# Context products ahead of the scores in TensorE's attention units

**Profiler page.** One profiled execution on the slowest core, in us unless ns is written; L12 is line 12 of the kernel. 1 busy time (PEld: TensorE's weight loads), 2 busy tenths in 40 slices (PEclk: granted clock), 3 DMA queues, 4 the chain that ended last, 5 costly groups with the idle time before them and its releaser, 6 DMA issues. The chain is left out here.

```text
span 1044.9 us, 23278 instructions
## 1 busy us (share of the span) xinstructions
PE 855.5 (82%) x6326; PEld 562.0 (54%) x6326; DVE 722.9 (69%) x1891; ACT 647.1 (62%) x1306; POOL 609.4 (58%) x635
## 2 busy tenths in 40 slices
PE   2079999899899889789889889832099999899996
PEld 1024444444344444344444434421099999899996
DVE  2167888788788787698698698634157777577664
ACT  3368697687687687577677767511055566465563
POOL 2303466378668668558658747784255555465554
PEclk9569999999999999899989999955589999999999
DMA  5853304314413413404404401441443343333341
GB/s 166 218 117 81 82 22 106 77 36 120 110 36 107 123 32 109 126 24 117 125 1 119 125 1 39 123 148 38 114 131 102 101 111 89 92 104 106 98 113 31
DMA packets 82128, 97.14 MB, mean 93 GB/s; under 512 B 14640, under 2 KB 65467, under 8 KB 82001
## 3 DMA queue, kind: packets, MB, share of 16 engines
q1 hardware_dynamic: 71088, 72.19, 27.0%
q0 software_dynamic: 10048, 22.18, 6.5%
q10 hardware_dynamic: 864, 1.25, 0.4%
HBM read 40.90 MB, written 25.98 MB: 64 GB/s over the span
## 5 line engine op out<-in xcount | busy, mean ns | idle before, releaser
L651 DVE SCALAR_TENSOR_TENSOR probs<-ps_s,cap 128x1024 f32<-128x1024 f32 x256 | 304.5, 1216 | 70.5 <-PE ps_s L420 45.4
L506 ACT ACTIVATE probs<-probs 128x1024 f32<-128x1024 f32 x256 | 262.6, 1053 | 68.0 <-DVE probs L651 66.6
L1147 ACT ACTIVATE hidT<-ps_h,b_now 128x128 f32<-128x128 f32 x568 | 161.9, 368 | 111.9 <-PE ps_h L1107 88.0
L420 PE MATMUL ps_s<-q_stack,k_stack 128*128 128x512 f32 x512 | 168.8, 447 | 47.8 <-DMA k_stack<-ctx_n 27.9
L899 POOL TENSOR_TENSOR ctx_n<-ctx_n,prod 128x512 f32<-128x512 f32 x112 | 144.7, 1292 | 46.1 <-DVE prod L673 41.5
L1107 PE MATMUL ps_h<-xT,w_now 128*128 128x128 f32 x1136 | 152.7, 278 | 3.5 <-DVE xT L1166 3.5
L1117 PE MATMUL ps_y<-probs,hidT 128*128 x1136 | 151.6, 277 | 0.1
L1107 PEld LDWEIGHTS ps_h<-xT,w_now 128*128 128x128 f32 x1136 | 140.6, 195 | 3.7 <-DVE xT L1166 3.7
L439 PE MATMUL ps_d<-probs,place 128*32 128x512 f32 x1024 | 135.9, 603 | 7.1 <-ACT den_sb L518 7.1
L430 PE MATMUL ps_c<-probs,v_sb 128*32 128x512 f32 x1024 | 141.3, 625 | 0.1
L1117 PEld LDWEIGHTS ps_y<-probs,hidT 128*128 128x128 f32 x1136 | 139.1, 193 | 0.8 <-issue 0.6
(11 more groups left out here) (136 smaller groups left out, 1033.6 us busy)
## 6 DMA issues: line engine op xcount, KB each, us to landing
q_stack<-part SPq DMA_DIRECT2D x128, 128.0 KB
k_stack<-part SPq DMA_DIRECT2D x112, 128.0 KB
rows<-sorted_scratch SPq DMA_DIRECT2D x71, 129.0 KB, 2.1
rows<-sorted_scratch SPq DMA_DIRECT2D x71, 65.0 KB, 1.8
rows<-mid_scratch SPq DMA_DIRECT2D x71, 64.0 KB, 1.9
x_in<-x_dram SPq DMA_DIRECT2D x8, 512.0 KB, 4.1
x_res<-x_dram SPq DMA_DIRECT2D x8, 512.0 KB, 4.9
xy<-adjT_dram SPq DMA_DIRECT2D x6, 512.0 KB, 4.2
```

Source lines behind the costliest of these rows:

```text
L420: last = pe.matmul(ps_s[hp][:, n, :], k_stack[par][:, h, j * P:(j + 1) * P], q_stack[par][:, h, half * NQ:(half + 1) * NQ], start=True, st ...
L506: act.activation(buf, buf, ACT.Exp).then_inc(probs_ready, 1)
L651: dve.scalar_tensor_tensor(out=probs[:, u % RING, 2 * hp:2 * hp + 2, :], in0=ps_s[hp][:, :, :], scalar=-CLIP, in1=c, op0=ALU.max, op1=ALU. ...
L1147: act.activation(hidT[:, n % 2, m, :], ps_h[n % 2][m // 2][:, m % 2 * P:m % 2 * P + P], ACT.Gelu, bias=b1_now[:, n % 4, m:m + 1]).then_inc ...
```

**Old kernel.**

| | us |
|---|---|
| median of 3 runs (1050.54 to 1053.79) | 1051.54 |
| the profiled execution | 1046.65 |
| its span | 1044.9 |
| TensorE matmul busy | 855.5 (82%) |
| VectorE busy | 722.9 (69%) |
| ScalarE busy | 647.1 (62%) |
| GpSimd busy | 609.4 (58%) |

**Computes.**

```python
# attention, on the layer-normed x: 4 heads of 32, 8 chunks of 128 keys
scores = clip(q @ k / sqrt(32), -10, 10)        # per batch, head, query, chunk
scores = where(mask == 0, -10, scores)
attn = softmax(scores, axis=-1)                 # over the 128 keys of one chunk
ctx = sum over chunks of attn @ v               # each chunk has its own softmax
out = layernorm(ctx @ Wo.T + bo + x) * gamma + beta
# experts, on layernorm(x + out): the two best of 8, weighted by a softmax
out = sum over the two experts of w_e * (gelu(x @ W1[e] + b1[e]) @ W2[e] + b2[e])
```

**Patch.** In each unit of the loop, the context of two units ago is issued ahead of the two groups of scores instead of behind them. The denominators, transposes and pieces stay where they were, and so do all waits inside the helpers.

```diff
                 for s in range(UNITS):
                     bb, u = before(b, s, 2)
+                    if lagged(b, s, 2, first, tail):
+                        context(bb, par if s >= 2 else 1 - par, u)
                     if not tail:
                         scores(b, par, s, 0)
                     if not tail:
                         scores(b, par, s, 1)
-                    if lagged(b, s, 2, first, tail):
-                        context(bb, par if s >= 2 else 1 - par, u)
                     if lagged(b, s, 2, first, tail):
                         denominators(bb, u)
```

**Forecast.** TensorE was taken as the engine with least slack in the attention units. 5 us gained less 1 us more waiting for exp gave about 4 us off 1051.5, so 1047.5 us, 8 times in 10 between 1039 and 1055.

**After the run.** Run time went up by 3.8%.

The kernel became slower: 1090.18 us (median of 4 runs, 1086.88 to 1090.63) against 1051.04 us, a ratio of 1.0381 with a 95% interval of 1.0361 to 1.0402, so about 39 us. The profiled execution has a span of 1088.3 us against 1044.9. A lower clock is no part of that: the mean granted clock of TensorE was 0.930 after and 0.926 before.

A forecast was written before the change was run, and what follows sets the result against it.

The forecast's parts named there:

- The order of these four does not change the amount of work; the change can only move waits.: In attention units on TensorE, reordering scores, context, denominators and transposes was to leave the work equal and only move waits.
- The scores' waits for VectorE to clip their bank: On TensorE, 17 waits, 14.8 us in all; about 11 us was to leave its queue, 5 us counted at the end.
- The first should fall and the second rise by about as much, with no net effect: ScalarE's waits, 95.3 us for the context and 66.6 us for the clip, were to shift by about equal amounts.
- The way to a slower time that was named: Four units of each of eight batches wait 0.3 us for exp, 10 us more, giving 1058 us; slower had chance 0.2.

**Why the prediction was wrong.**

The change was forecast to save about 4 us, to 1047.5 us; it cost 39 us, 3.8%. The main cause has two parts of about equal size. First, TensorE crosses twice as often between column tiles (context and denominators) and the whole array (everything else). With the context as one matmul over the whole array, of one head in place of four, the added crossings are gone, and the change costs 1.86% in place of 3.81%, so the crossings are about 20 us; in the old order that matmul leaves the time as it was (ratio 1.0009). Second, the scores come a context later, and they start chains through other engines that TensorE itself waits for: the order alone, with no crossing added, cost 1.0186 less 1.0009, about 18 us. Each figure holds to about 5 us. The parts are not prices that hold by themselves: with two crossings added and the scores left first (transposes put between context and denominators), the kernel took only about 4 us more (ratio 1.0038).

"The order of these four does not change the amount of work; the change can only move waits." This was said of scores, context, denominators and transposes, which make a unit (half of the queries against one chunk of keys, 16 units to a batch), and it is the step that failed first. The order does change TensorE's time with no wait in sight: an undisturbed unit took 3.80 us before and 4.16 us after, and TensorE's busy time grew by 42.5 us with the same 6326 instructions. Context and denominators run as four 128-by-32 column tiles, all else over the whole array, and the old order kept the two together. The Trainium skill, "TensorEngine Tiling (Array Packing)", section "Key Properties", says that changing the tiling mode drains TensorE; the trace agrees in that the two added changes took 0.36 us of a unit, and that the weight loads behind them began only with their matmuls (632.88 and 632.89 us), where the denominators' behind the context had begun 0.43 us ahead. The cost of a crossing could have been read from the kernel before: there the context, with denominators behind it, took 0.88 us, and the denominators, with transposes behind them, 0.97.

The scores' waits for VectorE to clip their bank were counted as time to win: 11 of 14.8 us off TensorE's queue, and half of that off the end. The first half held, as these waits fell to 2.6 us. The second did not. With the context, as one matmul over the whole array, ahead only in the two units of a batch where most of these waits lay, and no crossing added, the scores waited 8.5 us less, the denominators 9.4 us more for ScalarE's copy, and the time stayed (ratio 0.9991 against 1.0009 without). TensorE had waited because VectorE and ScalarE were late, and it met them again one step later. The share that reached the end was not told apart from nothing.

"The first should fall and the second rise by about as much, with no net effect" was said of ScalarE's waits for context and clip. The signs were right (62 us less, 107 us more), the balance was not. Scores start chains: from the scores of unit 13 over VectorE's clips and statistics and ScalarE's exponentials and normalisation back to TensorE's transposes behind unit 14 took 10.19 us before and 10.21 after, and the context was put ahead of the first link. With the context ahead in units 5 and 13 alone, and no crossing added, units 13 and 14 took 1.1 us more in each of five batches, as much as with the context ahead everywhere, and the kernel lost about 5 us (2 to 8 by the intervals). The rest of the 18 us was not tried unit by unit; with the context ahead everywhere, units 5, 6 and 8 of one batch took about 0.3 us more each.

The way to a slower time that was named, contexts waiting 10 us more for exp and a time of 1058 us, did not happen: that wait went from 4.3 us to 8.0 us at the weight load, so the distance of two units between scores and context covered most of it.

**What to carry to other kernels.**

Before reordering matmuls, mark each group as column-tiled or whole-array and count the borders, the places in the loop where one kind follows the other: start-to-start times show a border's cost, idle time does not. A wait is worth filling only if the engine that was waited for is not met again at the next wait; look one step further on. And what starts a chain through other engines that the issuing engine later waits for should be issued ahead of work whose result is wanted late.

**What the runs showed of the hardware.**

A border between column tiles and the whole array costs TensorE about 0.1 to 0.2 us at a granted clock of 1.00, and it is counted as busy: from start to start, the work ahead of it merely takes longer (a context 1.00 us in place of 0.88, a piece of transposes 0.53 in place of 0.36). The weight load behind a border began with its matmul, not ahead of it.

The price of a border in the kernel's time depends on who else is late. With the transposes put between context and denominators, four borders in a unit in place of two, TensorE was busy for 25.4 us more than in the kernel before, but its waits up to the end of the attention phase fell from 140.5 to 117.7 us, and the kernel took only about 4 us more (ratio 1.0038). In the changed order the added borders took 40.5 us of TensorE's time and about 20 us of the kernel's.
